# Embedding products with their high and low parts stacked in the contraction, and block 0's embedding work laid between the setup's products

### Which function is being tuned?

```python
h = (emb[x] @ W + b) * sqrt(512)                        # x: 16 x 256 ids, emb: 12500 x 75, W: 75 x 512
n = layernorm(h)                                        # attention, 16 heads of 32, 4 kv heads, causal, alibi
q, k, v = n @ Wq, n @ Wk, n @ Wv
p = softmax(q @ k.T / sqrt(32) + alibi + window_mask)
h = h + (p @ v) @ Wo
n = layernorm(h)                                        # ffn: 64 arrows of rank 16, the top 4 by norm
vecs = einsum('arh,bsh->bsar', A, n)
routes = one_hot(top_k(norm(vecs), 4)).sum / 4
delta = einsum('bsa,ajr,bsr->bsj', routes, B, einsum('bsa,bsar->bsr', routes, vecs))
h = h + n @ Wf.T + bias + delta                         # out: 4096 x 512
```

### Which lines change?

`e_tok` and `e_scaled` hold the 76 columns twice. Two overlapping windows of 128 and 120 columns of that pair are turned, four transposes where there were two, and give `et_a`/`et_b` (`e2_a`/`e2_b`): 76 high rows and 52 high rows again in the first, 96 low rows and 24 high rows in the second. The weights are laid out to match by eight small SBUF to SBUF DMAs in the setup (`stack_high`, `stack_low`). So q, k, v and the residual take two passes of 128 and 120 rows. GpSimd makes the second copy of the columns (`double`). In the setup, `w_query` arrives in four DMAs, and block 0's `e_turn`, `gram_product` and `e2_turn` stand between the folding products, with its q, k and v behind them; only two 32-row memsets are left of eight. The order in every queue is rearranged: k is made first and q last, both halves of q through one PSUM bank, k and v in `ps_o`; `x_turn(f, 0)` heads the iteration, and `stats` and `norm_x` of tile 0 close the one before. The splits of the large weights are placed anew among the pieces of blocks 0 and 1.

```diff
+    E2 = 2 * EA
+    SHIFT = E2 - 120
+    assert EA == 76 and SHIFT == 32
...
+        e_tok = sb("e_tok", [P, TT, E2])
+        e_scaled = sb("e_scaled", [P, TT, E2])
+
+        et = e_scaled[:, :, :].rearrange("p t n -> p (t n)")[:, 0:S]
+        et_a = sb("et_a", [P, S], F32R)
+        et_b = sb("et_b", [P, S], F32R)
...
             sp.dma_start(w_emb[EMB:EA, :], b_tok.rearrange("(o n) -> o n", o=1)).then_inc(small_in, 16)
-            sp.dma_start(w_query, w_q.rearrange("(c p) n -> p c n", p=P)).then_inc(qkv_in, 16)
-            sp.dma_start(w_key, w_k.rearrange("(c p) n -> p c n", p=P)).then_inc(qkv_in, 16)
-            sp.dma_start(w_value, w_v.rearrange("(c p) n -> p c n", p=P)).then_inc(qkv_in, 16)
+            for c in range(DC):
+                sp.dma_start(w_query[:, c, :], w_q[c * P:(c + 1) * P, :]).then_inc(q_in[c], 16)
...
+            def stack_high(first, second, signal):
+
+                sp.dma_start(second[0:EA - SHIFT, :].bitcast(F32), first[SHIFT:EA, :].bitcast(F32)).then_inc(signal, 16)
+                sp.dma_start(second[EA - SHIFT:EA, :].bitcast(F32), first[0:SHIFT, :].bitcast(F32)).then_inc(signal, 16)
+
+            def stack_low(first, second, low, signal):
+
+                sp.dma_start(first[EA:P, :].bitcast(F32), low[0:P - EA, :].bitcast(F32)).then_inc(signal, 16)
+                sp.dma_start(second[96:120, :].bitcast(F32), low[P - EA:EA, :].bitcast(F32)).then_inc(signal, 16)
+
+            sp.wait_ge(const_dve, 1)
+            sp.wait_ge(set_act, 5)
+            stack_high(m_a, m_b, m_stacked)
+            sp.wait_ge(set_dve, 6)
+            stack_low(m_a, m_b, m_low, m_stacked)
+            stack_high(we_a, we_b, we_stacked)
+            stack_low(we_a, we_b, we_low, we_stacked)
...
+            def stack_first(b, c):
 
                 after_apart(sp, s_done, b - 1, HEADS, GROUP * (c + 1))
                 rows = slice(HD * c, HD * (c + 1))
-                for slot, part in enumerate((k_h, k_l, k_h)):
+                if c == 0:
+                    after_apart(sp, kh_ready, b, 1, 1)
+                for slot, part in ((0, k_h), (2, k_h), (1, k_l)):
+                    if c == 0 and slot == 1:
+                        after_apart(sp, kl_ready, b, 1, 1)
                     sp.dma_start(k_stack[HD * slot:HD * (slot + 1), c, :].bitcast(F32),
                                  part[rows, :].bitcast(F32)).then_inc(stacked[c], 16)
-                for slot, part in enumerate((q_h, q_h, q_l)):
+                if c == 0:
+                    after_apart(sp, qh_ready, b, 2, 2)
+                for slot in range(2):
                     dst = q_stack[HD * slot:HD * (slot + 1), c, :, :, :].rearrange("p g t q -> p (g t q)")
-                    src = part[rows, :, :].rearrange("p g s -> p (g s)")
+                    src = q_h[rows, :, :].rearrange("p g s -> p (g s)")
                     sp.dma_start(dst.bitcast(F32), src.bitcast(F32)).then_inc(stacked[c], 16)
+
+            def stack_last(b, c):
+                if c == 0:
+                    after_apart(sp, ql_ready, b, 2, 2)
+                rows = slice(HD * c, HD * (c + 1))
+                dst = q_stack[2 * HD:STACK, c, :, :, :].rearrange("p g t q -> p (g t q)")
+                src = q_l[rows, :, :].rearrange("p g s -> p (g s)")
+                sp.dma_start(dst.bitcast(F32), src.bitcast(F32)).then_inc(stacked[c], 16)
...
+            def double(b):
+                after_apart(pool, gathered, b, 16 * TT, 16 * TT)
+                nc.gpsimd.tensor_copy(e_tok[:, :, EA:EA + EMB], e_tok[:, :, 0:EMB]).then_inc(doubled, 1)
...
             pool.wait_ge(idx_in, 16)
-            pool.wait_ge(const_pool, 7)
+            pool.wait_ge(const_pool, 8)
             gather(0)
+            double(0)
+            rstd_attn(0)
+            keep(0)
             iteration(-1)
...
+            def e_hi_b(b):
+                after(act, kept, b - 1, 1, 1)
+                act.wait_ge(et_done, b + 1)
+                nc.scalar.copy(et_b[0:120, :], ps_turn[:, :][0:120, S:2 * S]).then_inc(etb_ready, 1)
...
-                nc.scalar.copy(e2_h[0:EA, :], ps_o[:, :][0:EA, 0:S]).then_inc(e2h_ready, 1)
+                nc.scalar.copy(e2_b[0:120, :], ps_o[:, :][0:120, S:2 * S]).then_inc(e2b_ready, 1)
+                nc.scalar.copy(e2_a[:, :], ps_o[:, :][:, 0:S]).then_inc(e2h_ready, 1)
...
+            nc.scalar.mul(we_a[0:EA, :], w_emb[0:EA, :], ROOT).then_inc(set_act, 1)
             act.wait_ge(set_pe, 1)
             nc.scalar.copy(wc_t[:, :, 0:EA], ps_turn[:, :].rearrange("p (c n) -> p c n", c=DC)[:, :, 0:EA]).then_inc(set_act, 1)
             act.wait_ge(set_pe, 2)
             nc.scalar.copy(gram[0:EA, :], ps_acc[0:EA, 0:EA]).then_inc(set_act, 1)
+            e_full(0)
+            e_hi(0)
+            e_hi_b(0)
             act.wait_ge(set_pe, 3)
...
+            act.wait_ge(set_pe, 4)
+            nc.scalar.copy(m_a[0:EA, D:QKV], ps_vec[0:EA, 1, 0:QKV - D]).then_inc(set_act, 1)
+            e2_hi(0)
+            k_hi(0)
+            q_hi(0, 0)
+            q_hi(0, 1)
+            v_out(0)
             iteration(-1)
...
             def e_lo(b):
-                after(dve, kept, b - 1, 1, 1)
-                dve.wait_ge(eth_ready, b + 1)
-                nc.vector.tensor_tensor(et_l[0:EA, :], ps_turn[:, :][0:EA, 0:S], et_h[0:EA, :].bitcast(F32),
+
+                dve.wait_ge(etb_ready, b + 1)
+                nc.vector.tensor_tensor(et_b[0:96, :], ps_turn[:, :][0:96, S:2 * S], et_b[0:96, :].bitcast(F32),
...
-            for m in (we_h, we_l, m_h, m_l, et_h, et_l, e2_h, e2_l):
-                nc.vector.memset(m[64:P, :].bitcast(F32), 0.0)
+                    stats(b, 0)
+                    norm_x(b, 0)
+
+            for m in (we_b, m_b):
+                nc.vector.memset(m[64:96, :].bitcast(F32), 0.0)
             nc.vector.memset(arrows[:, NA:NA + TOPK], LARGEST).then_inc(const_dve, 1)
             dve.wait_ge(const_dve, 1)
             dve.wait_ge(set_act, 1)
...
+            e_lo(0)
+            variance(0)
+            dve.wait_ge(set_act, 4)
...
-            def passes(dst, chunks):
-                n = 3 * len(chunks)
-                i = 0
-                for l_h, l_l, r_h, r_l in chunks:
-                    for lhs, rhs in ((l_h, r_h), (l_h, r_l), (l_l, r_h)):
-                        mm = nc.tensor.matmul(dst, lhs, rhs, start=(i == 0), stop=(i == n - 1))
-                        i += 1
+            def two_passes(dst, l_a, l_b, r_a, r_b):
+                nc.tensor.matmul(dst, l_a, r_a, start=True, stop=False)
+                return nc.tensor.matmul(dst, l_b[0:120, :], r_b[0:120, :], start=False, stop=True)
+
+            def turn_both(dst, src):
+                for t in range(TT):
+                    nc.tensor.transpose(dst[:, t * P:(t + 1) * P], src[:, t, 0:P], ident[:, :])
+                    mm = nc.tensor.transpose(dst[0:120, S + t * P:S + (t + 1) * P], src[:, t, SHIFT:E2], ident[:, :])
                 return mm
 
             def e_turn(b):
-                pe.wait_ge(gathered, b * (16 * TT) + 16 * TT)
-                free((v_ready, b - 1, 1, 1))
-                for t in range(TT):
-                    mm = nc.tensor.transpose(ps_turn[:, :][0:EA, t * P:(t + 1) * P], e_tok[:, t, :], ident[:, :])
-                mm.then_inc(et_done, 1)
+                pe.wait_ge(doubled, b + 1)
+                free((otl_ready, b - 2, KV, 4), (etl_ready, b - 1, 1, 1))
+                turn_both(ps_turn[:, :], e_tok).then_inc(et_done, 1)
 
             def gram_product(b):
                 pe.wait_ge(etf_ready, b + 1)
-                free((xl_ready, b - 2, TT, 2), (e2l_ready, b - 1, 1, 1))
+                free((xl_ready, b - 2, TT, 2), (v_ready, b - 1, 1, 1))
                 for t in range(TT):
                     mm = nc.tensor.matmul(ps_o[:, :][:, t * EA:(t + 1) * EA], et[0:EA, t * P:(t + 1) * P], gram[0:EA, :],
                                           start=True, stop=True)
@@ -959,35 +1057,32 @@
             def e2_turn(b):
                 pe.wait_ge(e2_ready, b * TT + TT)
                 free((utl_ready, b - 2, 2 * TT, 2), (var_ready, b, TT, TT))
-                for t in range(TT):
-                    mm = nc.tensor.transpose(ps_o[:, :][0:EA, t * P:(t + 1) * P], e_scaled[:, t, :], ident[:, :])
-                mm.then_inc(e2t_done, 1)
+                turn_both(ps_o[:, :], e_scaled).then_inc(e2t_done, 1)
 
             def k_product(b):
                 pe.wait_ge(e2l_ready, b + 1)
-                free((utl_ready, b - 2, 2 * TT, 3), (otl_ready, b - 1, KV, 1), (etl_ready, b, 1, 1))
+                free((e2l_ready, b, 1, 1))
                 cols = slice(D, D + KD)
-                passes(ps_turn[:, :][:, 0:S], [(m_h[:, cols], m_l[:, cols], e2_h[:, :], e2_l[:, :])]).then_inc(k_done, 1)
+                two_passes(ps_o[:, :][:, 0:S], m_a[:, cols], m_b[:, cols], e2_a[:, :], e2_b[:, :]).then_inc(k_done, 1)
 
             def q_product(b, i):
                 pe.wait_ge(e2l_ready, b + 1)
                 if i == 0:
```

(182 more changed lines are left out.)

271 lines of the change are left out of this document (129 added, 142 removed).

### Where does the old version spend its time?

The page is one execution under the profiler, slowest core; times in us unless marked ns, Lnnn a source line. Parts: engine busy times, 40 slices in busy tenths (PEclk is TensorE's granted clock), DMA queues, the critical chain, the costliest instruction groups (busy, mean ns, idle before and its releaser), DMA issues.

```text
span 940.0 us, 19767 instructions
## 1 busy us (share of the span) xinstructions
PE 898.0 (96%) x5588; PEld 719.5 (77%) x5588; DVE 575.0 (61%) x1896; ACT 512.1 (54%) x1596; POOL 379.8 (40%) x382
## 2 busy tenths in 40 slices
PE   4568999999999999999999999999999999999998
PEld 2447878878787888878787887878787787878766
DVE  3366847557584756757475674847567474756643
ACT  2376646646464664646466564646657455565621
POOL 1233444425344442534444353444435343444412
PEclk9568999999999999999999999999999999999999
DMA  5344012040301204030220403022030402113000
GB/s 178 81 144 119 12 51 61 15 96 14 78 17 51 59 14 95 14 84 11 57 52 15 94 14 91 12 56 45 26 84 14 95 11 58 40 27 83 12 12 23
DMA packets 28772, 49.77 MB, mean 53 GB/s; under 512 B 7520, under 2 KB 14688, under 8 KB 28748
## 3 DMA queue, kind: packets, MB, share of 16 engines
q1 hardware_dynamic: 27660, 48.17, 20.2%
q0 software_dynamic: 1088, 1.31, 0.9%
HBM read 9.60 MB, written 8.39 MB: 19 GB/s over the span
## 4 chain that ended last, share of the span: by engine, by line
PE 92%; ACT 2%; DVE 2%; SPq 1%; issue 1%; DMA 1%; POOL 0%; ACTq 0%; DVEq 0%; POOLq 0%
PE ps_vec L1084 19%; PE ps_acc L1125 19%; PE ps_t L1009 9%; PE ps_acc L1096 9%; PE ps_vec L1050 9%; PE ps_s L1000 8%; PE ps_o L1028 4%; PE ps_vec L940 3%; PE ps_vec L1042 2%; PE ps_o L1064 2%; PE ps_turn L940 2%; PE ps_o L1115 1%; PE ps_turn L1115 1%; PE ps_turn L1028 1%; DMA q_stack<-q_l 1%
## 5 line engine op out<-in xcount | busy, mean ns | idle before, releaser
L372 POOL TENSOR_TENSOR work<-work,row_inv 128x768 f32<-128x768 f32 x128 | 188.4, 1472 | 192.4 <-DVE row_inv L710 192.3
L498 ACT COPY work<-ps_t 128x512 f32<-128x512 f32 x192 | 113.6, 592 | 90.2 <-PE ps_t L1009 89.0
L487 ACT ACTIVATE work<-ps_s,row_min 128x128 f32<-128x128 f32 x256 | 94.3, 368 | 117.1 <-PE ps_t L1009 66.3
L700 DVE CUSTOM_DVE_ANT_0 ps_s<-ps_s,mask 128x128 f32<-128x128 f32 x256 | 74.3, 290 | 109.8 <-PE ps_s L1000 106.3
L1009 PE MATMUL ps_t<-ident,work 128*128 128x128 f32 x768 | 120.1, 280 | 5.9 <-ACT work L498 3.9
L1000 PE MATMUL ps_s<-k_stack,q_stack 96*128 96x256 f32 x512 | 113.7, 309 | 12.3 <-ACT work L489 7.3
L1000 PEld LDWEIGHTS ps_s<-k_stack,q_stack 96*128 96x128 f32 x512 | 89.7, 196 | 42.1 <-ACT work L489 14.4
L489 ACT ACTIVATE work<-ps_s,row_min 128x256 f32<-128x256 f32 x256 | 120.4, 470 | 0.0
L703 DVE CUSTOM_DVE_ANT_0 ps_s<-ps_s,mask 128x256 f32<-128x256 f32 x256 | 118.7, 464 | 0.0
L394 POOL TENSOR_TENSOR shared_a<-route,v_sum 128x1024 f32<-128x1024 f32 x32 | 61.9, 1935 | 125.1 <-DVE v_sum L767 125.1
L1009 PEld LDWEIGHTS ps_t<-ident,work 128*128 128x128 f32 x768 | 93.3, 143 | 24.3 <-issue 7.3
(11 more groups left out here) (151 smaller groups left out, 1979.4 us busy)
## 6 DMA issues: line engine op xcount, KB each, us to landing
q_stack<-q_h SPq DMA_DIRECT2D x128, 128.0 KB, 2.4
q_stack<-q_l SPq DMA_DIRECT2D x64, 128.0 KB, 2.4
out<-shared_a SPq DMA_DIRECT2D x32, 256.0 KB, 2.0
k_stack<-k_h SPq DMA_DIRECT2D x128, 32.0 KB, 1.8
shared_a<-a_t SPq DMA_DIRECT2D x2, 1024.0 KB, 6.2
k_stack<-k_l SPq DMA_DIRECT2D x64, 32.0 KB, 1.9
shared_a<-b_t SPq DMA_DIRECT2D x2, 1024.0 KB, 5.4
work<-w_q SPq DMA_DIRECT2D x1, 1024.0 KB, 5.6
```

The source lines that it names most:

```text
L372: nc.gpsimd.tensor_tensor(pair, pair, scale.unsqueeze(3).broadcast_to([P, 2, 3, P]), ALU.mult).then_inc(norm_ready, 1)
L487: nc.scalar.activation(expo[:, g, 0:P], ps_s[:, h % 2, 0:P], ACT.Exp, scale=-1.0, bias=row_min[:, c, g, 0:1], accum_out=row_sum[:, c, g, 0:1])
L498: nc.scalar.copy(dst.rearrange("p g q -> p (g q)"), ps_t[:, :]).then_inc(prob_ready, 1)
L700: nc.vector.tensor_tensor_reduce(out=ps_s[:, h % 2, 0:P], in0=ps_s[:, h % 2, 0:P], in1=mask[:, P:S], scale=1.0, scalar=LARGEST, op0=ALU.ad ...
```

### How long did it take before?

| what | value |
|---|---|
| median of 3 runs | 942.58 us |
| profiled execution | 941.79 us, span 940.0 us |
| TensorE (PE) busy | 898.0 us, 96% of the span |
| DVE, ACT, POOL busy | 575.0, 512.1, 379.8 us |
| chain that ended last | PE 92%, ACT 2%, DVE 2% |
| PE busy, slices 1 to 4 of 40 (tenths) | 4 5 6 8, then 9 or more to slice 39 |
| granted PE clock, slices 1 to 4 (tenths of full) | 9 5 6 8, then 9 |
| DVE memsets of `we_h` ... `e_l` and `arrows` (L897, L898) | 0.90 to 4.74 us |
| ACT table load, then `we_h` (L640) | starts at 4.82, 6.12 us |

### What was expected?

TensorE was taken to set the pace from about 80 us on. Net 0.8 us a block over some 14 blocks (11 us) and 5 us at the start, off 942.6, gave 926.6, stated as 926.5 us, range 918.5 to 935.

### Did it help?

The edit cost 1.9% of the run time.

The changed kernel takes 960.75 us (median of 4 runs, 959.04 to 963.5) against 942.98 us beside it; the ratio is 1.0193, with an interval of 1.0177 to 1.0208.

A forecast was written before the change was run, and what follows sets the result against it.

The forecast's parts named there:

- unlikely case: TensorE waiting at every block head and before k, 1.5 us in each of 15 blocks: 949 us; slower 0.05.
- Removed passes: In each block, seven 256-column q, k, v passes (0.80 us) and two residual passes (0.46 us) dropped, saving 1.26 us.
- Added work and order on TensorE: In each block, four added transposes cost 0.3 to 0.4 us, and e_turn standing alone 0.1 us more.
- The start: Before block 0's first scores: about 5 us hidden, perhaps 1 us from fewer memsets, less DMAs and waits; 5 us net.

### Why was the prediction wrong?

The prediction was 926.5 us, within 918.5 to 935, with 0.93 for faster; the kernel took 960.75 us, 2% slower than the 942.98 us of before.

**The main cause.** In the changed order VectorE runs `e_scale` (scaling the gathered embedding by rstd, SBUF to SBUF) ahead of `ut_lo` (the low part of the turned ffn vectors, read from PSUM), and GpSimd runs `add_bias` right behind a `normalise` (scaling of the softmax weights). `e_scale` then waits out both GpSimd operations and takes 2.46 us instead of 0.49; `ut_lo` comes late, and TensorE's `values(b, 0)` (weights times v) waits for the PSUM bank that `ut_lo` still has to read, 1.4 us a block in 14 blocks, 19.7 us in all. With `ut_lo` put ahead of `e_scale` alone the changed kernel took 944.76 us, with `add_bias` moved back alone 944.88 us, with both 939.88 us. The kernel before with these two orders alone took 964.54 us, with 21.1 us of that wait. The doubled width of `e_scale` has no part in it: with 76 of its 152 columns written the time was 959.91 us.

**The step that failed.** The prediction held TensorE alone to set the pace, because the others were less busy in the stretch that it read, and took the other queues to keep up in any order. (The 16.32 us of 20 that it gives for the busiest of the others are TensorE's own weight loads; VectorE was busy for 15.34.) A share of busy time did not show who stands behind whom. The prediction named possible waits of TensorE for `norm_x`, for the doubled columns and for the copies of the scaled embedding, and gave them 1.5 us a block only as an unlikely case, 949 us. That 1.5 us was near the 1.4 us measured is luck, as the wait stood in another place and had another cause: the order of VectorE's queue against GpSimd's was in the diff, and was not followed. The kernel before had the warning in its trace: in its block 1, where `normalise` starts 0.5 us ahead of `e_scale`, the pair took 1.16 us against 0.43 in block 0.

This step alone does not account for the miss. With both orders put back the kernel took 939.88 us, still 13.4 us above the 926.5 and outside the range. The two terms below are what is missing: a block saved 0.18 us and not 0.8, which is some 9 us over 14 blocks, and next to nothing is left of the 5 us at the start.

**Removed passes: right.** q, k, v and residual were to save 1.26 us a block. Distances between starts, summed by kind of product over nine blocks in the middle of the run, give 0.96 us for q, k and v (2.64 to 1.68 us a block) and 0.47 us for the residual (1.48 to 1.01), 1.43 together. With a third pass (the first one issued twice) in every such product of the kernel with both orders put back, these grew by 1.3 us a block again, and the time from 939.88 to 953.58 us. That is 0.93 us a block: the rest of the 1.3 went into time that TensorE otherwise loses ahead of `x_turn`.

**Added work and order on TensorE: undersized.** The two extra transposes in each turn were priced at 0.3 to 0.4 us a block and 0.1 us for a turn standing alone; the turns went from 0.36 to 0.95 us a block, 0.59 more. The rest was not priced. With both orders put back TensorE still waits 0.19 us a block for `norm_x` (at `x_turn`) and 0.20 us for `route_arrows`, and its stretches of `out_chunk` (0.39 us more, the first wait in it), `weight_turn` (0.31 more) and `vec_chunk` (0.19 more, the second wait in it) outweigh that of `score` (0.25 less). So that kernel's block is 0.18 us shorter than before (54.37 against 54.55), not 0.8. The wait for `route_arrows` stands behind another SBUF-to-SBUF `tensor_scalar` of VectorE, the one that selects the routes: it takes 0.98 us over a `normalise`, against 0.20 us in the kernel before. No run moved it.

**The start: wrong.** Block 0's embedding work between the setup's products was to bring 5 us. Fewer memsets let TensorE begin at 6.57 instead of 8.99 us, but then it waited 3.3 us for the gathered and doubled columns and 4.8 us for the DMA that stacks the folded weights, which was put at 2.5. k began at 26.96 us, where q had begun at 26.69; the first scores came 1.4 us earlier, and by block 0's residual that was gone too (78.02 against 78.07 us). The granted clock of TensorE goes with it. From the first scores to that residual the kernel before took 41.13 us at a mean granted clock of 0.62 (37 to 78 us), the changed one 42.48 us at 0.54. Three of the kernels with orders put back have the same program up to there; they took 41.54 us at 0.60, 41.67 at 0.58 and 43.45 at 0.50 (the lower level, 1.2 GHz, throughout), and came to the residual at 76.06, 77.33 and 79.01 us. So what the start saved by that point, 2 us at most, is of the size of what the clock took or gave back, 1.9 us; why the clock differed is open.

### To carry to other kernels

Where an order is changed on an in-order engine, follow the operation behind the moved one: what it frees, and who stands waiting for that. A `tensor_scalar` of VectorE from SBUF to SBUF is to be placed where GpSimd is idle, or its price is the rest of GpSimd's operation, and of the next one if that follows at once. The view of a line shows it: compare the shortest with the median duration of one form. A bundle of a saving and a new order is worth undoing in parts: here the removed passes saved 1.4 us a block, the added work and the small waits took 1.25 of it back, and two moved calls cost 1.46 more.

### What did the runs show of the hardware?

An SBUF-to-SBUF `tensor_scalar` of VectorE took 0.29 us with GpSimd idle and up to 1.43 us with a GpSimd tensor_tensor running, whatever its width (249 ns at least with 76 columns, median 1186; 285 and 1226 with 152). Where a second GpSimd operation stood ready behind the first, the first of two VectorE instructions ended with the first GpSimd operation and the second only with the second (2.46 us for the pair). The one that selects the routes (128 x 64) shows the same, 0.20 us or 0.98 to 1.14. The two-input operations of VectorE with one input in PSUM kept their length in the same place: the masked minimum of 128 x 256 took 0.47 us, and 0.46 to 0.47 with GpSimd idle. So did a `tensor_reduce` from SBUF to SBUF with one input (128 x 512): with `ut_lo` alone put ahead of `e_scale` it ran inside a `normalise` and took 0.68 us, and all 64 of them took 0.67 to 0.69.
